# Key projections in two passes of 128 rows, with the loop's softmax, value copies and routing rearranged

## The diff under test

Key groups inside the loop are computed in two passes that use all 128 rows of TensorE: the three products of 96 rows make 288 rows, of which 2 x 128 go in the two passes, and the last 32 rows of four groups go as four matmuls on four sets of 32 rows. The spread copies of A and of the context that this needs are made by transfers (`ctx_spread` and those after it). The values of pair 0 are copied from their banks straight to their place by ScalarE and VectorE; the values of the other pairs are moved in four transfers a pair instead of eight. Scores, maxima and subtraction go by halves. Ranks, row numbers and scatters of a pair come one turn earlier, the addresses of the pads are computed in turn 13, and the order of the tail is changed. Lines that only cut tiles to their first 96 rows, and the new semaphores, are left out here.

```diff
-        b_lo = split[:, :, :].rearrange("p n k -> p (n k)")[0:C, 0:2 * HP * D].rearrange("p (a c d) -> p a c d", a=2, c=HP)
-        a_hi = sb("a_hi", [C, 2, HP, D], F32R)
-        a_lo = sb("a_lo", [C, 2, HP, D], F32R)
+        b_lo = split[:, :, :].rearrange("p n k -> p (n k)")[:, 0:2 * HP * D].rearrange("p (a c d) -> p a c d", a=2, c=HP)
+        a_hi = sb("a_hi", [P, 2, HP, D], F32R)
+        a_lo = sb("a_lo", [P, 2, HP, D], F32R)
+        a_left = split[:, 4, :].rearrange("p (a c d) -> p a c d", a=2, c=2)
...
-        o2_bank, rank_bank = bank[6][:, 0:P], bank[6][:, 400:408]
-        lg_bank = bank[7][:, 384:392]
+        o2_bank = bank[6][:, 0:P]
+        lg_bank, rank_bank = bank[7][:, 384:392], bank[7][:, 400:408]
+        last_rank_bank = bank[6][:, 400:408]
...
-        Z_PARTS = 8 * 16
+        Z_PARTS = 4 * 16
+        THIRD = C // 3
+
+        def ctx_more(n):
+
+            return 7 * 16 * ((n + 1) // 2)
 
         def z_total(p):
 
-            return Z_PARTS * (p // 3 + 1)
+            return Z_PARTS * len(range(p, 0, -3))
+
+        def z_copy(copy, n, b, h2, *how):
+
+            g = order[n][2]
+            src = bank_of(n)[L * b:L * (b + 1), 256 * h2:256 * (h2 + 1)].rearrange("p (c d) -> p c d", d=D)
+            return copy(z_all[L * h2:L * (h2 + 1), 0, b, 2 * g:2 * g + 2, :], src, *how)
...
             def z_apart(p):
 
-                for half in range(2):
-                    sp.wait_ge(kz_ok, number[VALUES, p, 2 * half + 1] + 1)
-                    wait(sp, o2_ps, p - 2)
-                    for b in range(2):
-                        for h2 in range(2):
-                            sp.dma_start(z_all[L * h2:L * (h2 + 1), p % 3, b, 4 * half:4 * half + 4, :],
-                                         z_in[L * b:L * (b + 1), h2, 4 * half:4 * half + 4, :]
-                                         ).then_inc(z_in_ok[p % 3], 16)
+                sp.wait_ge(kz_ok, number[VALUES, p, 3] + 1)
+                wait(sp, o2_ps, p - 2)
+                for b in range(2):
+                    for h2 in range(2):
+                        sp.dma_start(z_all[L * h2:L * (h2 + 1), p % 3, b, :, :], z_in[L * b:L * (b + 1), h2, :, :]
+                                     ).then_inc(z_in_ok[p % 3], 16)
+
+            def ctx_spread(n):
+
+                q = n % 2
+                sp.wait_ge(ctxt_lo_ok, n + 1)
+                for to, of_ in ((ctxt_hi[C:P, q, :], ctxt_lo[0:THIRD, q, :]),
+                                (ctxt_again[0:C, q, :], ctxt_hi[0:C, q, :]),
+                                (ctxt_again[C:P, q, :], ctxt_lo[THIRD:2 * THIRD, q, :])):
+                    sp.dma_start(to.bitcast(F32), of_.bitcast(F32)).then_inc(ctx_more_ok[q], 16)
+                for r in range(4):
+                    sp.dma_start(ctxt_left[THIRD * r:THIRD * (r + 1), q, :].bitcast(F32),
+                                 ctxt_lo[2 * THIRD:C, q, :].bitcast(F32)).then_inc(ctx_more_ok[q], 16)
 
             ctx_load(2)
             ctx_load(3)
-            z_apart(0)
+            ctx_spread(1)
+            sp.wait_ge(a_hi_ok, 4)
+            sp.dma_start(a_hi[C:P, :, :, :].bitcast(F32), a_hi[0:THIRD, :, :, :].bitcast(F32)).then_inc(a_more_ok, 16)
+            sp.dma_start(a_lo[C:P, :, :, :].bitcast(F32), a_hi[THIRD:2 * THIRD, :, :, :].bitcast(F32)
+                         ).then_inc(a_more_ok, 16)
+            for r in range(4):
+                for c in range(2):
+                    sp.dma_start(a_left[THIRD * r:THIRD * (r + 1), :, c, :].bitcast(F32),
+                                 a_hi[2 * THIRD:C, c, r:HP:4, :].bitcast(F32)).then_inc(a_more_ok, 16)
             z_apart(1)
             for p in range(NT - 2):
+                if p % 2 == 0 and p // 2 + 2 < CB:
+                    ctx_spread(p // 2 + 2)
                 z_apart(p + 2)
...
             for p in range(NT - 1):
                 rstd(p)
-                if p >= 2:
-                    scatter(p - 2)
+                if p >= 1:
+                    scatter(p - 1)
             rstd(NT - 1)
-            scatter(NT - 3)
...
                     pe.wait_ge(kz_ok, was_of(n) + 1)
+                    if order[was_of(n)][:2] == (VALUES, 0):
+                        pe.wait_ge(z_ok, order[was_of(n)][2] + 1)
...
+            def keys_most(k):
+
+                o, q, g = bank_of(number[k]), k[1] % 2, k[2]
+                pe.wait_ge(ctx_more_ok[q], ctx_more(k[1]))
+                pe.wait_ge(kz_ok, was_of(number[k]) + 1)
+                for c in range(2):
+                    half = o[:, 256 * c:256 * (c + 1)]
+                    mm(half, a_hi[:, c, g, :], ctxt_hi[:, q, :], start=(c == 0), stop=False)
+                    mm(half, a_lo[:, c, g, :], ctxt_again[:, q, :], start=False, stop=False)
+
+            def keys_left(four):
+
+                q = four[0][1] % 2
+                for c in range(2):
+                    for r, k in enumerate(four):
+                        rows = slice(THIRD * r, THIRD * (r + 1))
+                        m = mm(bank_of(number[k])[:, 256 * c:256 * (c + 1)], a_left[rows, k[2] // 4, c, :],
+                               ctxt_left[rows, q, :], start=False, stop=(c == 1))
+                        if c == 1:
+                            m.then_inc(kz_ps, 1)
...
-                wait(pe, sub_ok, p)
                 for half in range(2):
+                    if p >= 1:
+                        pe.wait_ge(sub_ok, 2 * (p - 1) + half + 1)
...
-                m.then_inc(s_ready, 1)
+                    m.then_inc(s_ready, 1)
...
-                pe.wait_ge(sub_ok, min(p + 2, NT))
                 pe.wait_ge(pn_ok, p + 1)
                 for half in range(2):
+                    pe.wait_ge(sub_ok, 2 * min(p + 1, NT - 1) + half + 1)
...
-                    wait(pe, place_ok, p - 1)
                 else:
-                    pe.wait_ge(kz_ok, GROUPS)
-                pe.wait_ge(z_in_ok[p % 3], z_total(p))
+                    pe.wait_ge(kz_ok, number[VALUES, NT - 1, p - (NT - 2)] + 1)
+                if p == 0:
+                    pe.wait_ge(z_ok, 4)
+                else:
+                    pe.wait_ge(z_in_ok[p % 3], z_total(p))
...
-                if p >= 2:
-                    ranks(p - 2)
                 prob_transposes(p)
-                for g in keys_of(p):
-                    group(number[g])
+                keys = keys_of(p)
+                for k in keys[:3]:
+                    keys_most(k)
+                if p >= 1:
+                    ranks(p - 1)
+                if keys:
+                    keys_most(keys[3])
+                    keys_left(keys)
                 attend(p)
+                if p == PADDED:
+                    expert_counts(PADDED)
...
+            pe.wait_ge(a_more_ok, 10 * 16)
             for p in range(NT - 1):
                 slot(p)
-            expert_counts(PADDED)
-            fill(bank[5], 6)
+            fill(bank[5], 5)
             prob_transposes(NT - 1)
...
+                elif at == 0:
+                    z_copy(a, n, 1, 0, ACT.Copy)
+                    m = z_copy(a, n, 1, 1, ACT.Copy)
                 else:
-                    if g == 0 and at >= 1:
+                    if g == 0 and at >= 2:
...
+                if p == PADDED:
+                    prob_copy(p)
                 exps(p + 1)
-                if p >= 1 and values_of(p - 1):
+                if p >= 1:
                     group_copy(number[values_of(p - 1)[3]])
-                prob_copy(p)
+                if p != PADDED:
+                    prob_copy(p)
                 for g in keys_of(p):
                     group_copy(number[g])
                 if p >= 1:
@@ -911,10 +982,10 @@
             for p in range(NT - 2):
                 slot(p)
             group_copy(number[VALUES, NT - 1, 3])
+            exps(NT - 1)
             prob_copy(NT - 2)
-            exps(NT - 1)
+            gate_exp(NT - 3)
             prob_copy(NT - 1)
-            gate_exp(NT - 3)
...
+            def z_part(g):
+
+                n = number[VALUES, 0, g]
+                dve.wait_ge(kz_ps, n + 1)
+                z_copy(v.tensor_copy, n, 0, 0)
+                z_copy(v.tensor_copy, n, 0, 1).then_inc(z_ok, 1)
+
+            def heads(t, at, n):
+                return t[:, at:at + n].unsqueeze(2).broadcast_to([P, n, L])
+
+            def maxes(p, half):
+                dve.wait_ge(s_ready, 2 * p + half + 1)
+                v.reduce_max(smax[:, 8 * half:8 * half + 8], s_ps[:, 8 * half:8 * half + 8, :], AX.X).then_inc(max_ok, 1)
+
+            def subtract_max(p, half):
+                dve.wait_ge(max_ok, 2 * p + half + 1)
                 wait(dve, exp_ok, p)
-                v.tensor_tensor(ps_sb[:, :, :], s_ps, heads(smax), ALU.subtract).then_inc(sub_ok, 1)
+                v.tensor_tensor(ps_sb[:, 8 * half:8 * half + 8, :], s_ps[:, 8 * half:8 * half + 8, :],
+                                heads(smax, 8 * half, 8), ALU.subtract).then_inc(sub_ok, 1)
...
-                if p >= 2:
-                    read_ranks(p - 2)
```

(99 more changed lines are left out.)

## The computation

```python
x = layernorm(x + attn(x, key_tokens, value_tokens))      # gelu scores, l2 normalised
q, k, v = x @ Wq, ctx @ Wk, ctx @ Wv                      # 16 heads of 64
attn = softmax(einsum('bqhd,bkhd->bhqk', q, k) / 8)
x = layernorm(x + einsum('bhqk,bkhd->bqhd', attn, v).reshape(B, L, 1024) @ Wo + bo)
idx = argmax(x @ Wr + br); gate = softmax(x @ Wr + br)[idx]
x = layernorm(x + gate * (gelu(x @ W1[idx] + b1[idx]) @ W2[idx] + b2[idx]))
```

## Baseline

| | before |
|---|---|
| median of three runs | 303.77 us |
| profiled execution, its own time | 303.21 us |
| its span in the trace | 301.5 us |
| TensorE matmul busy | 273.5 us (91%) |
| VectorE busy | 199.5 us (66%) |
| ScalarE busy | 168.2 us (56%) |
| GpSimd busy | 85.2 us (28%) |
| TensorE's share of the chain that ended last | 65% |
| mean granted TensorE clock | 0.948 |

### Its profile

How to read it: one execution, slowest core, us unless ns; L and a number is a source line. 1 busy time by engine, 2 the same in 40 slices (tenths; PEclk the granted TensorE clock), 3 DMA queues, 4 the chain that set the end, 5 groups by cost and what they waited for, 6 DMA issues and landing times.

```text
span 301.5 us, 6711 instructions
## 1 busy us (share of the span) xinstructions
PE 273.5 (91%) x2147; PEld 225.1 (75%) x2147; DVE 199.5 (66%) x677; ACT 168.2 (56%) x393; POOL 85.2 (28%) x132
## 2 busy tenths in 40 slices
PE   8999999969999999999999999998983769999950
PEld 4799987569877977977887797786651259999950
DVE  2458994174757867687686687768676506888870
ACT  2895566374745844864684485476523027666630
POOL 4014634000010122022012102202211301888884
PEclk9999999957999999999999999999996859999995
DMA  3999300660336534633652553464458120222110
GB/s 104 384 401 399 61 2 2 139 139 2 86 72 136 131 81 104 162 79 82 151 120 65 117 136 80 94 142 100 112 131 229 52 54 20 73 56 64 49 35 7
DMA packets 23265, 33.58 MB, mean 111 GB/s; under 512 B 3757, under 2 KB 12847, under 8 KB 22976
## 3 DMA queue, kind: packets, MB, share of 16 engines
q1 hardware_dynamic: 21840, 30.77, 39.2%
q0 software_dynamic: 1248, 2.14, 2.3%
q10 hardware_dynamic: 144, 0.26, 0.4%
HBM read 11.61 MB, written 5.22 MB: 56 GB/s over the span
## 4 chain that ended last, share of the span: by engine, by line
PE 65%; POOL 11%; issue 9%; DVE 5%; DMA 5%; ACT 2%; SPq 2%; POOLq 1%; DVEq 0%; ACTq 0%
PE b L687 9%; PE b L659 8%; POOL out L508 6%; PE b L632 5%; PE b L670 5%; PE b L624 5%; PE b L626 5%; PE b L625 5%; PE b L569 5%; POOL kp_all L517 4%; PE b L634 4%; PE b L633 4%; PE b L773 2%; SPq L381 1%; DMA keyt_in<-in_keyt 1%
## 5 line engine op out<-in xcount | busy, mean ns | idle before, releaser
L865 ACT ACTIVATE z_all<-b 128x512 f32<-128x512 f32 x64 | 37.7, 593 | 62.1 <-PE b L634 54.8
L473 POOL TENSOR_TENSOR ve<-mv,eps 128x1 f32<-128x1 f32 x16 | 3.0, 186 | 145.1 <-DVE mv L1105 145.1
L624 PE MATMUL b<-ctxt_hi,a_hi 96*128 96x256 f32 x128 | 38.9, 304 | 1.4 <-ACT z_all L865 1.2
L626 PE MATMUL b<-ctxt_hi,a_lo 96*128 96x256 f32 x128 | 37.6, 293 | 0.0
L625 PE MATMUL b<-ctxt_lo,a_hi 96*128 96x256 f32 x128 | 37.5, 293 | 0.0
L861 ACT ACTIVATE kp_all<-b 128x512 f32<-128x512 f32 x64 | 35.1, 607 | 4.1 <-PE b L626 2.5
L934 ACT ACTIVATE kp_all<-b,kp_all 128x128 f32<-128x128 f32 x92 | 26.3, 370 | 14.4 <-PE b L773 14.4
L687 PE MATMUL b<-z_all,pt_sb 128*64 128x128 f32 x512 | 31.5, 276 | 1.3 <-ACT pt_sb L882 1.3
L687 PEld LDWEIGHTS b<-z_all,pt_sb 128*64 128x64 f32 x512 | 27.7, 137 | 4.0 <-ACT z_all L865 1.2
L659 PE MATMUL b<-kp_all,x1t_all 128*64 128x512 f32 x128 | 30.3, 594 | 0.0
L632 PE MATMUL b<-b_hi,ctxt_hi 96*128 96x512 f32 x64 | 28.1, 439 | 0.0
(11 more groups left out here) (138 smaller groups left out, 574.8 us busy)
## 6 DMA issues: line engine op xcount, KB each, us to landing
z_all<-z_all SPq DMA_DIRECT2D x128, 128.0 KB, 2.3
ew_all<-in_experts SPq DMA_DIRECT2D x1, 2576.0 KB, 15.6
routed_rows<-pad_row SPq DMA_DIRECT2D x8, 264.0 KB, 3.0
w_all<-in_w SPq DMA_DIRECT2D x1, 2048.0 KB, 20.1
kp_all<-routed_rows SPq DMA_DIRECT2D x23, 66.0 KB, 1.9
x_in<-in_x SPq DMA_DIRECT2D x2, 512.0 KB, 5.9
x1t_all<-in_xt SPq DMA_DIRECT2D x3, 256.0 KB, 4.1
keyt_in<-in_ctxt SPq DMA_DIRECT2D x8, 96.0 KB, 3.5
```

The source lines that it names most:

```text
L624: mm(half, ah, ctxt_hi[:, q, :], start=True, stop=False)
L626: m = mm(half, al, ctxt_hi[:, q, :], start=False, stop=True)
L865: m = a(z_in[:, :, 2 * g:2 * g + 2, :], o.rearrange("p (a c d) -> p a c d", a=2, c=2), ACT.Copy)
```

## Measured

Change in run time: -1.1%.

The changed kernel takes 299.07 us, the median of four runs (298.64 to 299.83); the kernel before, run beside it, takes 303.23 us. The ratio is 0.9886, with a 95% interval of 0.9855 to 0.9916. So it is faster by 1.1%, about 4 us (the two medians lie 4.2 us apart), where 11 us were forecast. The gain is clear of noise, but under 2%, so that among the forecast's outcomes it counts as "same", which was given 0.05. The time lies 0.6 us above the upper end of the range.

The account below looks back on a forecast made before the run. The prediction took TensorE to be the limit in the loop and summed loop 4.5, opening 6 and end 0.5 us to 11 us saved, giving 292.8 us, range 285.5 to 298.5 us.

Parts of the forecast that it names:

- The loop: 13 loop turns: TensorE is the limit, two-pass keys save 0.4 us a turn, about 5 us, 4.5 us after some loss.
- the key copies: In the loop, the keys' copies start late and together, which may return some of about 5 us, leaving 4.5 us.
- The end: Tail: pads issued 4 to 5 us earlier, GpSimd's new order gives nearly all of it back; gain 0.5 us.
- The opening: Before the loop: no wait for first values' transfers, transposes near 61.5 us, 1.5 us from fewer slow matmuls; 6 us.
- The strongest way to the other side: Small matmuls singly, late key copies 1 us in seven turns, tail chain 3 us, opening 4 us: 309.8 us; slower 0.05.

## Afterwards

### Why the prediction was too low by 6 us

The main cause is the values' handover. ScalarE copies a pair's values out of TensorE's banks into a tile with one buffer, and transfers that SyncE issues move them on into head order. The change moves them in four transfers that are issued after the fourth copy, where before eight were issued in two lots, the first after the second copy. The next pair's copies wait for the last of them. With the two lots put back alone the kernel took 293.0 us instead of 299.07 us, and ScalarE's wait for the transfers fell from 43.9 us to 4.0 us. That is 6.1 us, where the miss was 6.3 us.

That this run lands so near the forecast of 292.8 us is in part luck. In it the 13 turns gained 4.8 us against the kernel before, as forecast (4.5 us); but the stretch from there to the first expert tile lost 5.2 us where a gain of 0.5 us was forecast, and an opening 2.2 us better than forecast and an expert stage 1.9 us shorter made most of that up. GpSimd's new order in the tail cost the change 2.7 us (296.39 us with the old order alone). No run has both undone.

Three terms of the prediction's sum came out otherwise, and a fourth stretch stood in no term.

- The loop. It said that TensorE is the limit of a turn, that the keys' two passes of 128 rows, in place of three of 96, save about 0.4 us in each of 13 turns, and that after some loss 4.5 us remain. The saving was sized about right: an unstalled turn takes 10.22 us instead of 10.66 us, and with the two lots put back the two passes are worth 5.4 us over the 13 turns (132.06 us against 137.46 us). The failed step is that TensorE would stay the limit. The turn became a circle of copy, issue, transfer and copy: in the second turn the last copy ends at 72.79 us, the issues and the transfers end at 80.88 us, and the router's logits go on TensorE at 82.27 us, 0.92 us after it had run out of work. The first twelve turns came out at 10.22 to 11.43 us, and 13 turns took 137.01 us against 136.87 us before. The prediction named the four transfers in no term of its sum, though it used their predecessors for the opening. It suspected the key copies, and these cost little: with the two lots back the keys still come late and together, and most turns take 10.22 to 10.25 us.
- The end. It said that the pads (the rows that SyncE writes behind each expert's rows) would be issued 4 to 5 us earlier, and that GpSimd's new order, with the last pair's inverse deviation behind the scatter that waits for the pads, would give nearly all of it back: 0.5 us in the sum. The chain was priced about right: from the first to the last of the last three scatters it takes 6.92 us instead of 2.60 us, 4.3 us more. What failed is the gain it was to be set against. Measured from the attended values of pair 13 (TensorE's product of probabilities and values), the pads came 1.9 us later and not earlier (16.13 us behind them instead of 14.20 us), and the stretch from there to the first expert tile lost 6.19 us. One part of that is again the handover: ScalarE's copies of the last pair waited 7.15 us for the transfers of the pair before, and the turn after pair 13 took 12.64 us against 8.24 us. But with the two lots back the pads came only 1.0 us earlier than before the change (13.17 us behind). They still stand in the queue behind the last values: before the change these were issued by 221.19 us and the pads from 223.73 us, so the gap that earlier addresses could close was 2.5 us, and 4 to 5 us were not there to be gained. Of the 6.19 us, GpSimd's old order alone gives back 3.8 us in this stretch, the two lots alone 1.0 us; whether they add up, and where the rest goes, is open.
- The opening. It said 6 us, from ScalarE no longer waiting for the first values' transfers and from fewer slow matmuls. The direction was right, and the size too small: 8.31 us. The transposes start 5.3 us earlier, near the 4.7 us forecast. Mis-sized was the second part: from the transposes to the attended values the gain is 3.0 us where 1.5 us were forecast. The granted clock between 58 and 80 us is 1.00, where it was 0.77 before. With three passes this stretch still ended at 65.07 us, so 0.7 us of the gain comes from the two passes. The opening was not undone by itself, so its cause is read from the two traces alone: before, ScalarE idled for 4.96 us ahead of the first copy of pair 1, up to the end of a transfer of the first values; after, no transfer stands ahead of that copy, and it starts at 54.39 us instead of 59.43 us.
- The expert stage stood in no term and became 1.42 us shorter. Its first 4.7 us had a granted clock of 0.50 before, the lower of the two levels (1.2 GHz), after TensorE had stood idle for 4.40 us; after the change it is 1.00, and TensorE's filler matmuls, whose results nobody uses, run up to the first tile. The clock was not changed by itself, so this is read from the traces.

The strongest way to the other side, which had the small matmuls run singly, did not come about. Eight of them take 64.35 - 63.91 = 0.44 us, less than half of what eight of 128 rows take, 8 x (63.91 - 61.84) / 16 = 1.04 us. The Trainium skill, page "TensorEngine Tiling (Array Packing)", section "Theoretical Speedup", gives up to four times for a contraction of 32 rows; this case's trace shows 0.13 / 0.055 = 2.4 times.

The transfers that spread the context, the other candidate for the loop, do not start the delay, but they pass part of it on. SyncE issues them right behind the four value transfers (from 87.33 us, where the value issues end at 87.28 us), and in three of the six long turns the last thing that TensorE waits for is one of them, 1.2 us in all. The weight loads there wait 1.9 us for them. With the two lots back and the spread transfers kept, the weight loads waited 0.7 us for them, the matmuls not at all, and the 13 turns ran 4.95 us faster. Leaving the spread transfers out together with the two passes left 23.7 us of ScalarE's wait standing, but there it cost the 13 turns only 1.6 us (139.09 us against 137.46 us with the two lots). So about two thirds of the loss in the loop appears only where the two passes and the spread transfers are there too; which of these it hangs on, the shorter turn or the fuller queue, no run separates.

The Trainium skill, page "DMA: Bandwidth & Descriptors", section "Measured (HBM→SBUF, 128 partitions, SWDGE, issued from GpSimd)", advises to gather transfers to at least 1 MiB for 75% of the peak rate or more. No run here measures that path. For these transfers inside SBUF the larger ones took 4.3 us to land instead of 2.3 us, and the kernel with the smaller ones was 6.1 us faster. The first lot starts earlier, and after the last copy only half of the bytes are left to move (4.1 us from copy to landing instead of 8.1 us); no run sets the earlier start apart from the smaller size.

### What to carry to other kernels

When a tile with one buffer is filled by an engine and emptied by transfers, start emptying as soon as a part is full: fewer, larger transfers that start with the last fill put their whole time, here 8.1 us, between the last fill of one turn and the first of the next. Before pricing a saving on the engine that sets the turn, add up the next longest circle (fill, issue, transfer, fill), since a saving counts only down to that. On an in-order queue, put nothing that the last item needs behind a wait that is for another item.

### What the runs showed of the hardware

Four matmuls of 32 rows on four sets of rows overlap, but not fully: 0.055 us each, where one of 128 rows with the same 256 columns takes 0.13 us. SyncE's issue of four value transfers takes 2.48 us at 128 KB each and 3.12 us at 256 KB; their landing takes 2.3 us and 4.3 us (medians). So half as many transfers saved about 1.8 us of issue time a pair, but they began only after the last copy, and the turn waited longer.
